# A two-layer attention block on eight cores: conditioning turned by plain transposes, a mask product on 128 rows, and another static order

## The diff under test

The four products with `chunk_sum` become four plain transposes that land the 128 rows of a strip group unsummed; VectorE then sums the four strips with one reduce of 128 values per partition before it adds the bias. The making of `chunk_sum` goes away. The mask row of layer 0 becomes a tile of 128 rows, of which 127 are set to zero at the start (one more VectorE memset, of 512 bf16 values per partition), and its product uses all 128 rows of ones. The whole order and the choice of banks are new: among much else, `cond_silu`, `cond` and `mask1` go much later on their engines, `z_stats` of the first tile comes first on VectorE, and `heads` and `masks` on GpSimd come behind the first `z_rstd`. There are 60 warm-up products in place of 68, and 25 fills in place of 39.

```diff
 UNITS = SLOTS // 2
 PIECES = 3
-WARM_UP = 68
+WARM_UP = 60
 FILM_PART = (0.5, 1.0)
 CHUNKS = E // P
 CHUNK_ROWS = P // CHUNKS
...
 START = {
     "pe": dict(
-        x_t0=(8, 17, 23, 57),
-        k0=(13, 27, 49, 66),
-        q0=(18, 28, 37, 76),
-        cond=(46,),
-        qk_t=(45, 61, 86, 119),
-        film0=(84,),
-        film_t0=(102,),
-        out0=(129, 151, 158, 186),
-        x_t1=(156, 174, 190, 214),
-        film1=(120,),
-        film_t1=(140,),
+        x_t0=(5, 14, 20, 42),
+        k0=(10, 23, 31, 66),
+        q0=(15, 28, 41, 86),
+        cond=(64,),
+        qk_t=(52, 65, 97, 127),
+        film0=(79,),
+        film_t0=(92,),
+        out0=(124, 144, 163, 203),
+        x_t1=(147, 167, 198, 229),
+        film1=(128,),
+        film_t1=(153,),
...
     "dve": dict(
-        c_norm=(152, 170, 187, 210),
-        z_stats=(3, 6, 12, 16),
-        mask0=(2,),
-        z_norm=(5, 14, 19, 25),
-        cond_silu=(10,),
-        k0_max=(21, 39, 60, 77),
-        k0_shift=(24, 41, 64, 85),
-        k0_rec=(40, 54, 70, 108),
-        cond=(55,),
-        mask1=(31,),
-        film0=(111,),
-        film1=(167,),
+        c_norm=(146, 164, 195, 226),
+        z_stats=(0, 6, 8, 11),
+        mask0=(4,),
+        z_norm=(2, 12, 16, 36),
+        cond_silu=(56,),
+        k0_max=(18, 32, 44, 77),
+        k0_shift=(22, 34, 51, 84),
+        k0_rec=(39, 54, 70, 117),
+        cond=(76,),
+        mask1=(60,),
+        film0=(103,),
+        film1=(170,),
...
     "act": dict(
-        x_t0=(9, 22, 32, 63),
-        cond=(7,),
-        k0_e=(26, 44, 65, 89),
-        film_row0=(95,),
+        x_t0=(7, 19, 25, 50),
+        cond=(46,),
+        k0_e=(29, 37, 61, 94),
+        film_row0=(88,),
...
     "pool": dict(
-        heads=(0,),
-        z_rstd=(4, 11, 15, 20),
-        masks=(1,),
-        k0_norm=(42, 59, 74, 112),
+        heads=(3,),
+        z_rstd=(1, 9, 13, 21),
+        masks=(17,),
+        k0_norm=(47, 57, 75, 121),
...
 FILL = {
-    "k0": (22, 0, 0, 0),
-    "out0": (0, 7, 0, 0),
-    "y_t1": (0, 8, 0, 0),
-    "out1": (0, 0, 0, 2),
+    "k0": (14, 0, 0, 0),
+    "y_t1": (0, 8, 3, 0),
 }
...
-        cond_t, chunk_sum = sb("cond_t", [P, CHUNKS, CHUNK_ROWS]), sb("chunk_sum", [P, SEQS])
+        cond_t = sb("cond_t", [P, CHUNKS, CHUNK_ROWS])
-        mask0_i, mask0_row = sb("mask0_i", [1, SEQS * T], I32), sb("mask0_row", [1, SEQS * T], BF16)
+        mask0_i, mask0_row = sb("mask0_i", [1, SEQS * T], I32), sb("mask0_row", [P, SEQS * T], BF16)
...
@@ -409,11 +407,9 @@
             def turned_film(layer):
 
                 pe.wait_ge(film_row_ready[layer], 1)
-                pe.wait_ge(chunk_sum_ready, 1)
                 take(f"film_t{layer}", 0, film_ready[layer])
                 for j in range(2 * HALVES):
-                    mm = pe.matmul(bank(f"film_t{layer}", 0)[:, j * SEQS:(j + 1) * SEQS], film_row[layer][:, j * P:(j + 1) * P], chunk_sum[:, :],
-                                   start=True, stop=True)
+                    mm = pe.transpose(bank(f"film_t{layer}", 0)[:, j * P:(j + 1) * P], film_row[layer][:, j * P:(j + 1) * P], ident[:, :])
                 mm.then_inc(film_t_ps[layer], 1)
 
 
@@ -442,8 +438,8 @@
                     if t == 0:
                         pe.wait_ge(mask0_ready, 1)
                         pe.wait_ge(wk0_in, 16)
-                    pe.matmul(bank("k0", t)[:, 0:D].rearrange("p (h n) -> p h n", h=HALVES), ones_bf[0:1, :],
-                              mask0_row[0:1, t * P:(t + 1) * P].unsqueeze(1).to_broadcast([1, HALVES, P]),
+                    pe.matmul(bank("k0", t)[:, 0:D].rearrange("p (h n) -> p h n", h=HALVES), ones_bf[:, :],
+                              mask0_row[:, t * P:(t + 1) * P].unsqueeze(1).to_broadcast([P, HALVES, P]),
                               start=True, stop=False, skip_group_check=True)
                     by_channel(bank("k0", t), x_t[:, t, :, :], wk[0], fresh=False).then_inc(k0_ps, 1)
                 for t in turn(step, start["q0"]):
@@ -638,11 +634,13 @@
 
             def prepare_film(layer):
 
-                ps = bank(f"film_t{layer}", 0)[:, 0:2 * HALVES * SEQS].rearrange("p (j s) -> p j s", s=SEQS)
+                strips = bank(f"film_t{layer}", 0).rearrange("p (j k r) -> p j r k", k=CHUNKS, r=CHUNK_ROWS)[:, :, 0:SEQS, :]
                 dve.wait_ge(film_t_ps[layer], 1)
                 dve.wait_ge(first_in, 16)
-                done(dve.tensor_tensor(film_e[layer][:, :, :], ps, column(f"emb_b{layer}", 0, 2 * HALVES).unsqueeze(2).to_broadcast([P, 2 * HALVES, SEQS]),
-                                       ALU.add))
+                done(dve.tensor_reduce(film_e[layer][:, :, :], strips, AX.X, ALU.add))
+                settle()
+                done(dve.tensor_tensor(film_e[layer][:, :, :], film_e[layer][:, :, :],
+                                       column(f"emb_b{layer}", 0, 2 * HALVES).unsqueeze(2).to_broadcast([P, 2 * HALVES, SEQS]), ALU.add))
                 done(dve.tensor_scalar(film_half[layer][:, :, :].rearrange("p g h -> p (g h)"),
                                        column(f"film_scale{layer}", 0, 2 * HALVES), FILM_PART[layer], None, ALU.mult))
                 settle()
@@ -668,6 +666,7 @@
                 dve.tensor_tensor(mask1_parts[:, 2, :], mask1_rest[:, :], mask1_parts[:, 1, :], ALU.subtract).then_inc(mask1_ready, 1)
 
             dve.memset(ones_bf[:, :], 1.0).then_inc(ones_ready, 1)
+            done(dve.memset(mask0_row[:, :], 0.0))
             done(dve.memset(v1[:, :, :, :, :, :].rearrange("p t s q o c -> p (t s q o c)"), 0.0))
             settle()
             for o in range(2):
@@ -691,7 +690,7 @@
                                           ).then_inc(norm_done[s], 1)
                 for _ in turn(step, start["mask0"]):
                     dve.wait_ge(mask0_in, 16)
-                    dve.tensor_scalar(mask0_row[:, :], mask0_i[:, :], 1.0, -HIDDEN, ALU.is_equal, ALU.mult).then_inc(mask0_ready, 1)
+                    dve.tensor_scalar(mask0_row[0:1, :], mask0_i[:, :], 1.0, -HIDDEN, ALU.is_equal, ALU.mult).then_inc(mask0_ready, 1)
                 for _ in turn(step, start["cond_silu"]):
                     dve.wait_ge(cond_tanh_ready, 1)
                     dve.scalar_tensor_tensor(cond_silu[:, :], cond_tanh[:, :], 1.0, cond_sb[:, :], ALU.add, ALU.mult).then_inc(cond_silu_ready, 1)
@@ -699,9 +698,6 @@
                     dve.wait_ge(cond_t_ps, 1)
                     dve.tensor_scalar(cond_t[:, :, 0:SEQS], bank("cond_t", 0)[:, 0:CHUNKS * SEQS].rearrange("p (k s) -> p k s", s=SEQS), 0.5, None,
                                       ALU.mult).then_inc(cond_t_ready, 1)
-                    dve.wait_ge(ident_ready, 1)
-                    dve.tensor_reduce(chunk_sum[:, :], ident[:, :].rearrange("p (k r) -> p r k", r=CHUNK_ROWS)[:, 0:SEQS, :], AX.X, ALU.add
-                                      ).then_inc(chunk_sum_ready, 1)
                 for t in turn(step, start["k0_max"]):
                     dve.wait_ge(k0_ps, t + 1)
                     dve.tensor_reduce(k0_max[:, t, :, :].rearrange("p h s -> p (h s)"), bank("k0", t)[:, 0:D].rearrange("p (g n) -> p g n", n=T),
```

More of the change, by code:

```diff
@@ L52 @@
     "pe": dict(
-        x_t0=(8, 17, 23, 57),
-        k0=(13, 27, 49, 66),
-        q0=(18, 28, 37, 76),
-        v0=(34, 58, 87, 110),
-        cond=(46,),
-        qk_t=(45, 61, 86, 119),
-        att0=(62, 75, 107, 128),
-        y0=(71, 83, 116, 135),
-        film0=(84,),
-        film_t0=(102,),
-        y_t0=(109, 118, 139, 163),
-        out0=(129, 151, 158, 186),
-        x_t1=(156, 174, 190, 214),
-        k1=(164, 191, 209, 225),
-        q1=(165, 197, 205, 233),
-        film1=(120,),
@@ L69 @@
-        scores=(181, 213, 230, 245),
-        film_t1=(140,),
[L71 to L78, removed]
+        x_t0=(5, 14, 20, 42),
+        k0=(10, 23, 31, 66),
+        q0=(15, 28, 41, 86),
+        v0=(43, 53, 98, 106),
+        cond=(64,),
@@ new lines @@
+        qk_t=(52, 65, 97, 127),
+        att0=(63, 78, 110, 138),
+        y0=(74, 85, 119, 148),
+        film0=(79,),
+        film_t0=(92,),
+        y_t0=(105, 116, 142, 177),
+        out0=(124, 144, 163, 203),
+        x_t1=(147, 167, 198, 229),
+        k1=(157, 178, 209, 239),
+        q1=(158, 180, 211, 241),
+        film1=(128,),
+        scores=(175, 194, 225, 253),
+        film_t1=(153,),
+        v1=(172, 191, 219, 243),
+        probs_t0=(216, 230, 255, 274),
+        probs_t1=(201, 256, 258, 277),
@@ L79 @@
+        y1_0=(234, 260, 268, 283),
+        y1_1=(235, 267, 278, 288),
+        y_t1=(289, 298, 305, 311),
+        out1_0=(300, 307, 312, 315),
+        out1_1=(306, 313, 316, 318),
     ),
     "dve": dict(
-        b_norm=(106, 115, 136, 161),
-        c_norm=(152, 170, 187, 210),
-        z_stats=(3, 6, 12, 16),
-        mask0=(2,),
-        z_norm=(5, 14, 19, 25),
-        cond_silu=(10,),
-        k0_max=(21, 39, 60, 77),
-        k0_shift=(24, 41, 64, 85),
-        k0_rec=(40, 54, 70, 108),
@@ L90 @@
```

(121 more changed lines are left out.)

## The program it belongs to

```python
# layer 0
xn = layernorm(x); q = xn @ Wq + bq; k = xn @ Wk + bk; v = xn @ Wv + bv
k = where(src_mask == 1, -inf, k); v = where(src_mask == 1, 0, v)
q = softmax(q per head over 16 channels); k = softmax(k over tokens)
y = q @ (k^T v) per head
scale, shift = split(silu(emb) @ film_emb_W + film_emb_b)     # emb: (64, 512)
x = x + silu(layernorm(y) * (1 + scale) + shift) @ film_out_W + film_out_b
# layer 1: the same frame, with y = softmax(q @ k^T + mask) @ (v * mask) per head
```

## The kernel as it stood

| what | value |
|---|---|
| time, median of 3 runs | 74.05 us (74.04 to 74.16) |
| the profiled execution's own time | 73.99 us |
| its span (slowest core; cores 71.6 to 72.1) | 72.1 us |
| PE busy | 65.7 us (91%) |
| VectorE / ScalarE / GpSimd busy | 55.3 / 46.7 / 34.4 us |
| shares of the chain that ended last | PE 44%, VectorE 23%, GpSimd 8%, DMA 8%, issue 7%, ScalarE 3% |
| warm-up products (L422) | 68, 5.9 us busy; 39 of them in 2.81 us from 4.20 us |
| fill products (L377) | 39, 2.8 us busy |
| turning the conditioning (L415, both layers) | 1.9 us busy |
| PE busy in 43 to 52 us / 52 to 62 us / 62 to 72 us | 8.81 / 10.0 / 7.09 us |
| granted TensorE clock, by core | 0.994 to 1.000 |

### Its profile

The page is one execution under the profiler, slowest core; times in us unless marked ns, Lnnn a source line. Parts: engine busy times, 40 slices in busy tenths (PEclk is TensorE's granted clock), DMA queues, the critical chain, the costliest instruction groups (busy, mean ns, idle before and its releaser), DMA issues.

```text
span 72.1 us, 2298 instructions; the slowest of 8 cores (71.6 to 72.1 us)
## 1 busy us (share of the span) xinstructions
PE 65.7 (91%) x867; PEld 53.5 (74%) x867; DVE 55.3 (77%) x159; ACT 46.7 (65%) x143; POOL 34.4 (48%) x75
## 2 busy tenths in 40 slices
PE   3999699968999999999999969999999999998950
PEld 3999597837976496659677749997988889865820
DVE  2955489999568989969978879949899985796240
ACT  0260708709782862979569834796699899999900
POOL 5733453853324464066639499994033037464000
PEclk9999999999999999999999999999999999999999
DMA  0999999997970000000000000000000000000224
GB/s 1 275 159 242 321 275 288 286 295 236 341 298 8 10 0 0 0 0 9 0 0 5 0 0 9 0 0 0 0 9 0 0 9 0 9 0 0 73 73 145
DMA packets 2092, 6.09 MB, mean 84 GB/s; under 512 B 409, under 2 KB 1049, under 8 KB 1698
## 3 DMA queue, kind: packets, MB, share of 16 engines
q1 hardware_dynamic: 1504, 4.25, 20.5%
q10 hardware_dynamic: 578, 1.71, 7.7%
HBM read 5.41 MB, written 0.52 MB: 82 GB/s over the span
## 4 chain that ended last, share of the span: by engine, by line
PE 44%; DVE 23%; POOL 8%; DMA 8%; issue 7%; ACT 3%; SPq 1%; POOLq 1%; DVEq 0%; ACTq 0%
PE psum L395 11%; DMA by_seq_sb<-in_by_seq 8%; PE psum L574 6%; PE psum L590 4%; PE psum L541 4%; PE psum L381 4%; PE psum L387 4%; PE psum L605 3%; POOL c_rstd L853 3%; DVE xn L690 3%; DVE yn L690 2%; PE psum L562 2%; ACT h L930 2%; DVE c_stats L777 2%; POOL b_rstd L853 2%
## 5 line engine op out<-in xcount | busy, mean ns | idle before, releaser
L921 ACT ACTIVATE x_t<-psum,first_sb 128x128 f32<-128x128 f32 x16 | 6.4, 454 | 4.9 <-PE psum L381 4.9
L395 PE MATMUL psum<-x_t,w_sb 128*128 128x128 f32 x64 | 8.1, 277 | 0.0
L395 PEld LDWEIGHTS psum<-x_t,w_sb 128*128 128x128 f32 x64 | 7.5, 192 | 0.2 <-issue 0.2
L951 ACT ACTIVATE k_e<-psum,k_shift 128x64 f32<-128x64 f32 x16 | 4.8, 314 | 3.3 <-DVE k_shift L717 3.3
L422 PE MATMUL psum<-ones_bf 128*128 128x128 bf16 x68 | 5.9, 271 | 1.1 <-DVE ones_bf L670 1.1
L930 ACT ACTIVATE h<-psum,film 128x64 f32<-128x64 f32 x16 | 5.2, 405 | 2.7 <-DVE film L654 1.9
L896 POOL TENSOR_TENSOR v<-v,bias_v 128x512 f32<-128x512 f32 x4 | 4.8, 1197 | 4.4 <-ACT v L980 4.4
L422 PEld LDWEIGHTS psum<-ones_bf 128*128 128x128 bf16 x68 | 5.7, 128 | 1.1 <-DVE ones_bf L670 1.1
L980 ACT ACTIVATE v<-psum,first_sb 64x128 f32<-64x128 f32 x16 | 4.9, 360 | 1.4 <-PE psum L541 1.3
L796 DVE TENSOR_REDUCE scores_max<-psum 128x8 f32<-128x512 f32 x8 | 5.3, 680 | 0.0
L801 DVE TENSOR_TENSOR scores<-psum,scores_max 128x512 f32<-128x512 f32 x8 | 5.2, 682 | 0.1
(11 more groups left out here) (128 smaller groups left out, 168.6 us busy)
## 6 DMA issues: line engine op xcount, KB each, us to landing
film_w_sb<-in_film_w SPq DMA_DIRECT2D x2, 1024.0 KB, 9.5
w_sb<-in_w SPq DMA_DIRECT2D x1, 1024.0 KB, 10.1
wo_sb<-in_wo ACTq DMA_DIRECT2D x1, 640.0 KB, 9.1
x_rest_sb<-in_x_rest SPq DMA_DIRECT2D x1, 384.0 KB, 5.4
wq_sb<-in_wq ACTq DMA_DIRECT2D x1, 384.0 KB, 7.1
wv_sb<-in_wv ACTq DMA_DIRECT2D x1, 384.0 KB, 7.7
out<-x_rest_sb SPq DMA_DIRECT2D x3, 128.0 KB, 1.8
wk_sb<-in_wk ACTq DMA_DIRECT2D x1, 256.0 KB, 3.3
```

What stands on the lines that cost most here:

```text
L395: mm = pe.matmul(dst[:, c], weights[:, k, c], x_t[:, k, :], start=(fresh and k == 0), stop=(k == HALVES - 1), skip_group_check=not fresh)
L921: ins = act.activation(x_t[:, t, half, :], ps[:, half * P:(half + 1) * P], ACT.Identity, bias=column(f"norm_bias{layer}", half), scale=col ...
```

## Forecast, written ahead of the run

PE was taken to bound the kernel; gains of 1.2 + 0.6 + 0.5 = 2.3 us at best, less some 0.6 us for new stalls, gave 74.05 - 1.7 = 72.35 us. Predicted 72.3 us, in 8 of 10 cases 71.1 to 73.9 us.

## On the chip

Run time went down by 3.3%.

| | before | after |
|---|---|---|
| time, median of 4 runs | 74.10 us (74.04 to 74.31) | 71.56 us (71.22 to 71.89) |
| ratio of the times | | 0.9665, 95% interval 0.9638 to 0.9692 |
| the profiled execution's own time | 73.99 us | 71.69 us |
| span of its slowest core | 72.1 us | 70.0 us (a core whose first input came late; the others 68.8 to 69.5) |
| median of its eight cores' spans | 71.8 us | 68.9 us |

A forecast was written before the change was run, and what follows sets the result against it.

The forecast's parts named there:

- PE bounds the kernel: Whole kernel: PE is busy 65.7 of 72.1 us and hardly waits between 16 and 62 us.
- The front, 1.2 us: Start, up to tile 0's k0: `cond` behind `x_t0` and fewer warm-up products let k0 start near 7.5 us; 1.2 us gained.
- eight warm-up products fewer: Before tile 0's transposes: about 0.07 us each, so the transposes can start 0.5 us sooner.
- The wait behind the mask split, 0.6 us: VectorE's layer 1 mask split until 15.16 us makes PE wait 0.84 us for `k_e`; `mask1` later gains 0.6 us.
- Of 1.7 us of PE work in fills, turning and mask product, a third arrives: Up to 43 us layer 0's latency chain partly sets the time, so perhaps a third of 1.7 us arrives.
- The fills: On PE: fourteen fills fewer are 1.0 us.
- The turning: PE's transposes of the conditioning: 0.96 us per layer becomes some 0.7 with four transposes, 0.5 us for both layers.
- The mask product: On PE, layer 0's mask product: 0 to 0.1 us saved for each of four tiles.
- New stalls of the new order give back 0.6 us: VectorE and ScalarE, busy 87 to 94% in 52 to 62 us: new stalls give back some 0.6 us.
- The tail is hardly touched: The stretch of 62 to 72 us is a chain across engines that the change hardly touches.
- The strongest other side: Around PE's waits: fewer warm-up and fill products drop the clock to 1.2 GHz, ending at 75 us; chance of slower 0.15.

## Review

### Why the prediction was right in direction and range, and where its steps failed

The forecast was 72.3 us (71.1 to 73.9) and faster; measured were 71.56 us, 2.5 us less than before where 1.8 were forecast.

**The main cause** is the new order of work over all engines, with the choice of banks that belongs to it. With the old product forms it brought the time from 74.11 to 72.06 us; the new product forms brought the other 0.5 us, where in the old order they had brought nothing. The order works by bringing the first of the four tiles early through layer 0. ScalarE's first step on that tile's film values (`h`) waited 1.94 us for them and waits 0.44 us now, the tile's output product of layer 0 (out0) started at 27.88 in place of 30.93 us (28.92 us with the new order and the old forms), and its first product of layer 1 at 32.16 in place of 35.11 us, so PE had layer 1 work where it had waited or run fills. That the end hangs on this start is read from all kernels that were profiled. In ten of them some or all cores kept their clock (0.99 or more); in these the medians of that start lie between 32.2 and 36.7 us, and on each such core the last product ended 33.5 to 34.1 us behind it. With out0 of the first tile put back to its old place on PE in the new order, the first product of layer 1 started at 35.38 us and the gain was gone (74.88 us).

No single entry that was tried carries the gain. Splitting the layer 1 mask later gave, together with both product forms, 0.5 us in the old order, and splitting it early again cost nothing in the new one. Letting the first tile's out0 pass other work on PE cost 1.8 us in the old order, and undoing that in the new one cost 3.3 us, some 2.7 us of it by the order and the rest by a lower clock on some cores; in both, VectorE's list was left as it was, and it stood 2.5 us before an entry. Which smallest set of moves carries the 2.0 us, and how much of it is the banks, stays open.

Step by step:

- *PE bounds the kernel.* Right only in part. In the old order PE was busy because fills and work that had time filled the waits of one tile's chain. Both product forms alone took about 1.4 us off PE there (start to start, on the cores that kept their clock), and on these cores the last product ended at 69.07 in place of 68.98 us.
- *The front, 1.2 us, from taking `cond_tanh` (the conditioning's first step, which waits for a transfer) out of ScalarE's way and from eight warm-up products fewer.* The mechanism was right, the size off: the first k and q products of tile 0 started 0.5 us sooner (8.89 to 8.41, 10.11 to 9.57 us). ScalarE's `x_t` followed the start of the transposes by 0.51 in place of 1.35 us. The failed part is the warm-up. The forecast took 0.07 us for each product from a stretch in which the clock was already up, and saw the transposes 0.5 us sooner; x_t0 of tile 0 started at 6.94 us behind 60 products, where it had started at 6.85 us behind 68. Below is the warm-up row of one core each, before (the timeline up to 4.4 us) and after. The first ran 31 of its 68 products in 3.49 us, 0.11 us for each, and the rest faster; in the second, 60 took 5.91 us, as long as the 68 before on their core. Over five profiled executions with 60 and six with 68, the warm-up ended at 6.33 to 7.22 us with 60 and at 6.84 to 7.33 us with 68 (medians over the cores), 0.3 us apart in the mean, and single cores lay between 5.9 and 7.9 us.

```profile
1.13 3.49 PE L422 MATMUL psum<-ones_bf 128*128 128x128 bf16 x31 [1.13 <-DVE ones_bf L670]
```

```profile
1.13 5.91 PE L418 MATMUL psum<-ones_bf 128*128 128x128 bf16 x60 [1.13 <-DVE ones_bf L668]
```

- *The wait behind the mask split, 0.6 us.* Near for the old order, where moving the split together with both product forms gave 0.5 us, and 0.9 us at the last product against the forms alone; it was not run without them. Wrong as a term of this change, since moving it back in the changed kernel gave 71.44 us, the same.
- *Of 1.7 us of PE work in fills, turning and mask product, a third arrives.* The third came out near by luck, since it was right for none of its parts. The fills gave nothing (ratio 1.0021, 0.9998 to 1.0045), PE waited 0.5 us for `h_silu` (the input of out0 of the second tile) where seven of them had stood. The product forms gave 0.5 us in the time. The turning was forecast at 0.5 us less for both layers and took 0.7 us less, start to start (1.70 to 0.99 us). The mask product was mis-sized: 0 to 0.1 us was counted for each tile, and it was 0.2 us (5.09 to 4.27 us over the four tiles, with the k products behind it), half of it in the products behind it.
- *New stalls of the new order give back 0.6 us.* This step failed, and with the wrong sign. A new stall did come (PE waits 0.89 us before the first tile's y0), but when it was taken away, by splitting the mask early again, the time stayed the same. The forecast saw the order only as two waits removed at the start (1.2 and 0.6 us) plus unknown stalls (0.6 us against it), 1.2 us net; it was worth 2.0 us, though the 0.6 us for the mask split were nothing and the front gave 0.5 us at the first k product. The place to see it was ScalarE's wait of 1.9 us before tile 0's `h` in the trace before, on the chain that ended last: it waited for the film values, whose products stood late in the list (PE started them at 23.34 us before and at 20.99 us after).
- *The tail is hardly touched.* Right: 6.40 and 6.41 us from the first y_t1 to the last product.
- *The strongest other side: with fewer fills the clock falls to 1.2 GHz around PE's waits, 75 us.* It did not come in the changed kernel, whose cores kept 0.99 to 1.00. It came elsewhere, and the forecast's mechanism was a real one. With out0 of the first tile put back late in the new order, PE waited 1.58 us and four of eight cores then had a granted clock of 0.50 to 0.59 between 34 and 36 us, which cost them some 1.3 us at the last product. One core did the same in the old order with all its old fills, where out0 of the first tile had been moved ahead on PE, so fewer fills are not needed for it. Another fall, to 0.81 and to the end, came in nine of nine runs when the old order was left with less PE work ahead of its wait at 15 us, and in one of ten runs with the new fill counts alone (80.48 us); the forecast did not have that level.

### What to carry to other kernels

In a kernel where every engine walks a fixed list, ask first which item's chain sets the stretch. Here it was the first tile's way into layer 1: the end followed the start of its first layer 1 product by 33.5 to 34.1 us on every core that kept its clock, in every order that was profiled. Shortening the busiest engine's work buys nothing while its idle time is hidden under fills and under work that had time. A cheaper instruction in front of a fixed wait makes the wait longer, and the clock may fall behind a wait; look at the granted clock of every core after such a change. And a move in one engine's list alone does not price the idea behind it: the same move on PE cost 1.8 us when made in the old order and 3.3 us when undone in the new one, and both times VectorE, whose list had not been moved, stood 2.5 us before an entry.

### What the runs showed that was not expected

- The granted clock fell to 0.81 of 2.4 GHz in pairs of neighbouring cores, one to four pairs at a time, behind a wait of PE of 0.7 to 1.3 us near 15 us. It came in all nine runs with the mask product on 128 rows and the old order, and in one of the ten runs with the new fill counts alone (waits of 0.6 to 0.9 us in their profiled execution), while none of the thirteen runs of the kernel before beside them took over 74.30 us (its wait: 0.4 to 0.9 us). All these were on one chip. The six runs with the mask split moved kept 0.99 and more (waits of 0 to 0.46 us), but on another chip. A core could have the wait of 1.27 us and keep its clock, so the wait alone doesn't decide it; what does, the chip among it, is open.
- The other fall, to 0.50, came behind a wait of 1.58 us in the middle of the kernel and was over after about 3 us, on some cores and not on others with the same wait.
- A bf16 product on one row and 128 columns between fp32 products on 128 rows costs PE 0.2 us more than the same product on 128 rows with zeros in 127 of them (1.20 and 1.00 us from its start to that of the product behind the k products).
